# Loading the first stack of queries and keys head by head, with a semaphore for each head

**Profiler page.** How to read it: one execution, slowest core, us unless ns; L and a number is a source line. 1 busy time by engine, 2 the same in 40 slices (tenths; PEclk the granted TensorE clock), 3 DMA queues, 4 the chain that set the end, 5 groups by cost and what they waited for, 6 DMA issues and landing times. The chain is left out here.

```text
span 1274.1 us, 21111 instructions
## 1 busy us (share of the span) xinstructions
PE 1119.9 (88%) x6374; PEld 655.1 (51%) x6374; DVE 813.9 (64%) x1537; ACT 633.5 (50%) x1320; POOL 577.5 (45%) x589
## 2 busy tenths in 40 slices
PE   5989999999999976888897986997999998999965
PEld 2532222222222224455653664466889876877854
DVE  4799999999999837564455667895333332222246
ACT  1247777777777753545123442322555554444462
POOL 2003437764543563776321102477444367554511
PEclk9889999999999988999898988998999999999988
DMA  7751421312310022000000002101888888887887
GB/s 196 177 149 27 101 43 26 65 31 40 62 13 9 14 74 104 1 1 1 3 1 1 1 1 101 34 24 47 233 240 245 227 248 245 258 256 246 260 256 251
DMA packets 123694, 137.39 MB, mean 108 GB/s; under 512 B 47062, under 2 KB 98998, under 8 KB 122047
## 3 DMA queue, kind: packets, MB, share of 16 engines
q1 hardware_dynamic: 114367, 110.87, 33.2%
q0 software_dynamic: 9216, 25.18, 6.1%
HBM read 109.06 MB, written 24.12 MB: 105 GB/s over the span
## 5 line engine op out<-in xcount | busy, mean ns | idle before, releaser
L515 ACT ACTIVATE l_ret_store<-attn_st 128x512 f32<-128x512 f32 x512 | 280.1, 598 | 102.6 <-PE attn_st L422 92.5
L539 DVE TENSOR_REDUCE attn_neg<-attn_mx 128x8 f32<-128x1024 f32 x256 | 298.7, 1202 | 20.6 <-PE attn_mx L402 20.4
L2036 DVE SCALAR_TENSOR_TENSOR exp_sums<-exp_y_ps,moe_mask,exp_sums 128x256 f32 x159 | 77.0, 484 | 204.7 <-PE exp_y_ps L1947 98.3
L1938 PE MATMUL exp_h_ps<-keep_prod,moe_w 128*88 128x128 f32 x1272 | 170.4, 277 | 8.6 <-DMA moe_w<-in_w 4.9
L402 PE MATMUL attn_mx<-attn_k_st,attn_q_st 96*128 96x512 bf16 x512 | 154.1, 386 | 26.0 <-DVE attn_neg L539 14.5
L422 PE MATMUL attn_st<-attn_q_st,attn_k_st 128*128 128x512 bf16 x512 | 173.8, 384 | 2.8 <-ACT l_ret_store L515 2.1
L1938 PEld LDWEIGHTS exp_h_ps<-keep_prod,moe_w 128*88 128x88 f32 x1272 | 146.9, 158 | 28.0 <-DMA moe_w<-in_w 14.4
L434 PE MATMUL attn_o<-l_ret_store,l_ret_tab 128*32 128x512 f32 x1024 | 136.4, 605 | 0.8 <-ACT l_ret_store L515 0.8
L1900 POOL DMA_INDIRECT y_rows<-exp_sums,moe_dst_i x96 | 93.4, 973 | 83.4 <-DVE exp_sums L2036 75.1
L422 PEld LDWEIGHTS attn_st<-attn_q_st,attn_k_st 128*128 128x128 bf16 x512 | 48.2, 97 | 155.5 <-ACT l_ret_store L515 114.3
L1992 ACT ACTIVATE moe_ht<-exp_h_ps 88x256 f32<-88x256 f32 x159 | 60.4, 380 | 100.5 <-PE exp_h_ps L1938 100.4
(11 more groups left out here) (317 smaller groups left out, 1899.1 us busy)
## 6 DMA issues: line engine op xcount, KB each, us to landing
moe_w<-in_w SPq DMA_DIRECT2D x254, 176.0 KB
keep_prod<-in_w SPq DMA_DIRECT2D x64, 176.0 KB
exp_tiles<-y_rows SPq DMA_DIRECT2D x11, 768.0 KB, 10.5
parts<-l0b_front SPq DMA_DIRECT2D x32, 192.0 KB, 2.8
attn_q_st<-parts SPq DMA_DIRECT2D x48, 128.0 KB, 7.5
l_ret_tab<-in_tables SPq DMA_DIRECT2D x4, 1024.0 KB
exp_sums<-y_rows SPq DMA_DIRECT2D x5, 768.0 KB, 10.4
attn_k_st<-parts SPq DMA_DIRECT2D x8, 384.0 KB, 5.1
```

Of the source, the lines that this page charges most:

```text
L515: act.activation(probs[s % 2][:, h], st_ps[n % BANKS][:], ACT.Exp, scale=SCALE0).then_inc(exp_done, 1)
L539: dve.tensor_reduce(neg[m % 2][:, i], mx_ps[slot["score", n] % 2][:].rearrange("p (j k) -> p j k", k=P), AX.X, ALU.max, negate=True).then_ ...
L1938: mm = pe.matmul(h_ps[b % 2][0:HALF, j * P:(j + 1) * P], w1[n][:, k, j], xt[b % XB][:, 0, k], start=(k == 0), stop=(k == KT - 1))
L2036: dve.scalar_tensor_tensor(out=sums[:, bass.ds(at, 1)], in0=y_ps[b % 2][:, 0:E].unsqueeze(1), scalar=mask[:, b:b + 1], in1=sums[:, bass.ds ...
```

**Starting point.**

- time, median of 3 runs: 1276.39 us (1274.42 to 1276.42)
- the profiled execution's own time: 1277.06 us
- its span: 1274.1 us
- mean granted TensorE clock: 0.956 of full speed
- TensorE matmuls (PE) busy: 1119.9 us, 88%
- VectorE (DVE) busy: 813.9 us, 64%
- ScalarE (ACT) busy: 633.5 us, 50%
- GpSimd (POOL) busy: 577.5 us, 45%
- DMA, mean over the span: 108 GB/s

**Computes.**

```python
qkv = (x @ w_qkv.T).reshape(B, S, 3, H, D)
q, k, v = jnp.moveaxis(qkv, 2, 0)            # B=2, S=1024, H=16, D=16
# for every block j of 128 keys:
s = jnp.einsum('bhnqd,bhkd->bhnqk', qb, k_j) * scale
m_ij = jnp.max(s, axis=-1, keepdims=True)
p = jnp.exp(s - m_ij)
l_ij = jnp.sum(p, axis=-1, keepdims=True)
# running maximum, running sum and output are updated with m_ij, l_ij and p @ v_j
...
x = _layernorm(x + out @ w_out.T + b_out)
```

**Change tried.** The first stack is loaded in 36 DMAs instead of nine: for each of the four heads, three for its keys and six for its queries, all nine on the head's own semaphore. The bytes are the same. The score tiles of the first unit are made, and reduced, head by head with the four query tiles inside, where before the heads were inside, and the first tile of each head waits for that head's semaphore. All later stacks are loaded as before; the counts of their semaphores are adapted to the first stack's no longer using one.

```diff
--- before.py
+++ after.py
@@ -116,6 +116,7 @@
         saved = [sem(f"saved{i}") for i in range(SLOTS)]
         v_done, v_kept = sem("v_done"), sem("v_kept")
         stack = [sem(f"stack{i}") for i in range(BUFS)]
+        head_in = [sem(f"head_in{h}") for h in range(G0)]
         marked = sem("marked")
         scored, maxed = sem("scored"), sem("maxed")
         neg_chain, neg_split, neg_turned, neg_out = (sem(n) for n in (
@@ -164,6 +165,15 @@
             if s % KTS == 5 and s // KTS + 1 < UNITS:
                 claim("neg", s // KTS + 1)
 
+        def tile_of(n):
+
+            m, i = n // NB, n % NB
+            return (m, i) if m else (m, i % QT * G0 + i // QT)
+
+        def stacks_in(g):
+
+            return 16 * LOADS * (g // BUFS + (1 if g % BUFS else 0))
+
         block = ctx.enter_context(nc.Block())
 
         @block.sync
@@ -176,6 +186,18 @@
                     sp.dma_start(a["parts"][2 * (2 * b + half) + p, qk, :, :, cc * CH:(cc + 1) * CH]
                                  .rearrange("a r t -> r a t"),
                                  parts[64 * p:64 * p + 64, n % SLOTS]).then_inc(saved[n % SLOTS], 16)
+
+            def load_heads():
+                for n in range(4):
+                    sp.wait_ge(saved[n % SLOTS], 32 * saves[n])
+                for h in range(G0):
+                    for j, count in RUNS:
+                        qp, kp = PAIRS[j]
+                        sp.dma_start(k_st[0][D0 * j:D0 * (j + count), h], a["parts"][0, 1, kp:kp + count].rearrange(
+                            "a (d h) t -> h (a d) t", h=G0)[h]).then_inc(head_in[h], 16)
+                    for j, (qp, kp) in enumerate(PAIRS):
+                        sp.dma_start(q_st[0][D0 * j:D0 * (j + 1), h], a["parts"][0, 0, qp].rearrange(
+                            "(d h) t -> h d t", h=G0)[h]).then_inc(head_in[h], 16)
 
             def load_stack(g):
                 for n in range(4 * (g // 2), 4 * (g // 2) + 4):
@@ -220,7 +242,7 @@
             for n in range(len(blocks)):
                 save(n)
                 if n == 4:
-                    load_stack(0)
+                    load_heads()
                 if n == EARLY - 1:
                     sp.wait_ge(ready, 1 + PARTS)
                     sp.dma_start(k_st[0][STACK:P, 1:G0], k_st[0][STACK:P, 0:1].to_broadcast([P - STACK, G0 - 1, SEQ])
@@ -257,7 +279,7 @@
                     sp.dma_start(f["s_down"], a["s_down"].partition_broadcast(P)).then_inc(small_in, 16)
             sp.wait_ge(small_in, 64)
             for i in range(BUFS):
-                sp.wait_ge(stack[i], 16 * LOADS * len(range(i, GROUPS, BUFS)))
+                sp.wait_ge(stack[i], stacks_in(max(range(i, GROUPS, BUFS))))
 
         @block.gpsimd
         def _(pool):
@@ -391,11 +413,13 @@
 
             def score(n):
 
-                m, i = n // NB, n % NB
+                m, i = tile_of(n)
                 g, c = m // QC, m % QC
                 qt, h = i // G0, i % G0
-                if i == 0 and c == 0:
-                    pe.wait_ge(stack[g % BUFS], 16 * LOADS * (g // BUFS + 1))
+                if m == 0 and qt == 0:
+                    pe.wait_ge(head_in[h], 16 * LOADS)
+                if g and i == 0 and c == 0:
+                    pe.wait_ge(stack[g % BUFS], stacks_in(g))
                 bank = free_slot(slot["score", n])
                 q = q_st[g % BUFS][0:STACK, h, c * CH + qt * P:c * CH + (qt + 1) * P]
                 for half in range(2):
```

**Effect.** The edit hardly moved the run time (-0.49%).

| | before | after |
|---|---|---|
| time, median of 13 runs each | 1272.5 us (1269.45 to 1276.42) | 1268.18 us (1260.77 to 1270.97) |
| ratio, 95% interval | | 0.9951 (0.9934 to 0.9968) |
| the profiled execution's own time | 1277.06 us | 1268.77 us |
| its span | 1274.1 us | 1267.0 us |
| mean granted TensorE clock | 0.956 | 0.959 |

The kernel became faster, by about half a per cent. The ratio taken on the 13-run median is 1272.5 x (1 - 0.9951) = 6.2 us less, with an interval of 4.1 to 8.4 us. It is not the quotient of the two medians, which lie 4.3 us apart (0.9966, inside the same interval).

What follows compares the result with a forecast made beforehand. The prediction took the kernel, where the change acts, to be bound by the first stack's arrival. It removed 5.8 us of PE's wait: 1276.4 - 5.8 = 1270.6, given as 1270.7 us, range 1268.0 to 1274.3 us.

Steps and rivals of the forecast that it cites:

- the cost per issue would stay: On SyncE, each first-stack load would still take 0.43 to 0.46 us to issue, so head 0's nine are out at about 27.1 us.
- the prediction's way to the other side: First-stack loads cost about 1 us each; head 0 at about 34 us, saves 15 us late, about 1280 us; slower: chance 0.04.
- the prediction's reason for its long landing: Before the change, scores start 7.9 us after the first stack's last issue, since 1.5 MB have to land.
- head 0 would be in at 29.2 us: Head 0's 0.39 MB, issued by about 27.1 us, would land in about 2 us at 201 GB/s.
- the term of 5.8 us in the forecast: PE's wait before the first scores would shorten by 35.0 - 29.2 = 5.8 us.
- the first four scores need head 0 alone: At the first unit's start; heads 1 to 3 land at about 33, 37, 42 us, needed from about 38, 46, 55.
- SyncE's longer occupation would be harmless: SyncE issues until about 39.3 us instead of 27.1; second stack issued about 48 us, save backlog gone before 65 us.
- everything behind would be moved as a block: All work after the first scores, chained to them by semaphores, should start 5.8 us earlier.
- the rounds are paced by VectorE: From 35.0 us on, rounds of two scores and one block follow every 4.3 us, paced by DVE, without waiting for transfers.
- the clock would give nothing more: TensorE's clock, 0.58 in the 5.8 us after the wait, would fall in a shorter pause too, adding no gain.
- the level from which 5.8 us were taken: The time of the whole kernel before the change, taken as 1276.4 us.

**Why the prediction was right in its mechanism and off in its level.**

**The cause of the gain.** TensorE stood idle from the end of the eighth projection until the first stack of queries and keys was in, because the first score waited for nine loads of four heads. With head 0's nine loads on a semaphore of their own, and its four tiles made first, that wait fell from 11.32 to 4.95 us. Counted from the first load's issue, the first score came after 5.60 instead of 11.96 us, 6.36 us sooner. The kernel took 0.9951 of its former time (0.9934 to 0.9968), which is 6.2 us less (4.1 to 8.4).

**That the cost per issue would stay.** The prediction took 0.43 to 0.46 us for an issue, whatever its size. Nine issues took 4.08 us when a query load carried 128 KB and 4.07 us when it carried 32 KB, so the prediction's way to the other side, 1 us for a small load, did not come (at that price 36 issues take 36 us instead of 16.3, so what stands behind them would come some 20 us late, not 15 as it says). What fell is the time from issue to landing of a query load, from a median of 7.4 us to 1.8 us: before, the DMA engines were busy throughout (share 1.03), after, less than half (0.47). Before, they were not moving the stack alone: 201 GB/s over the 11.3 us are 2.3 MB, and the stack is 1.5 MB. SyncE issued saves and copies right behind it, so the prediction's reason for its long landing, the 1.5 MB, is only a part. The Trainium skill, page "DMA: Bandwidth & Descriptors", section "Rules for kernel authors", advises to coalesce many small transfers, as under 64 KB one pays mostly overhead. For the whole stack the runs agree: in 36 pieces of 32 to 96 KB, awaited together, it let the scores start 18.12 us after the first issue instead of 11.96, and the kernel took 1.0064 of the former time. For the first piece, which is what TensorE waits for, they go the other way: the nine small loads of head 0 let the scores start after 5.60 us.

**That head 0 would be in at 29.2 us.** TensorE started on it at 28.30 us. The load was issued 0.36 us sooner than in the profile before, and the scores began 1.53 us after the end of head 0's last issue, where about 2 us had been taken from its bytes and the rate of the full queue. So the term of 5.8 us in the forecast was somewhat small: counted from the first issue it was 6.36 us in the trace.

**That both parts are needed.** The prediction leaned on the new order with the sentence that the first four scores need head 0 alone, and that heads 1 to 3 come before their turn. With the new order alone and the nine loads as before, the kernel took 1275.09 us, ratio 0.9998. With the separate loads and the old order it took 1272.56 us, ratio 0.9986 (0.9968 to 1.0003): its first score started just as early, at 27.83 us, but PE then waited for heads 1 and 3, 10.66 us in all, and the transpose of the first maxima was, counted from the first issue, 0.67 us later than in the kernel before. The two parts together brought it 6.70 us earlier. The gain belongs to the pair.

**That SyncE's longer occupation would be harmless.** It was. The second stack was issued at 51.09 us, not about 48, and TensorE waited for no load of this stage but head 0's. The backlog of saves was gone before 65 us, as forecast: the save issued at 61.53 us had waited 0.7 us for its block, and the next one waited 3.1 us. With heads 1 to 3 loaded in nine issues instead of 27 (18 loads in all), the sixth block's save was issued 8.8 us sooner and the second stack 10.1 us sooner; the kernel took 1268.43 us, and the ratio was 0.9945 (0.9925 to 0.9965), no measurable difference from 0.9951.

**That everything behind would be moved as a block.** It was: from the second round of scores to the transpose of the first unit's maxima it took 32.58 us after and 32.59 us before, and at the end of attention the kernel was 7.27 us ahead (460.43 for 467.70 us). When the first score was held back until all heads were in, the transpose moved by 12.72 us for a start that moved by 12.52 us, and the kernel took 1281.85 us.

**That the rounds are paced by VectorE.** The prediction reads the rounds of 4.3 us so, and this is wrong. In the kernel before, over six rounds:

```profile
core 0: us, PE busy (x) PEld busy (x) DVE busy (x) ACT busy (x) POOL busy (x), PEclk, DMA share, GB/s
46.02:71.89 25.87, 25.87 (x98) 16.00 (x97) 24.46 (x31) 8.19 (x18) 0.78 (x3) 1.00 0.69 153
```

TensorE has no idle time there, and VectorE, busy for 24.46 of the 25.87 us, waits a little for ScalarE in each round, which waits for TensorE. So TensorE sets the pace. The sum does not change by this: an engine without idle time carries an earlier start through in full, but by this reading a cheaper reduce on VectorE would not shorten these rounds.

**That the clock would give nothing more.** The clock fell in the shorter pause too: over the first round of scores the granted clock was 0.67 after the wait of 4.95 us and 0.64 after the one of 11.32 us. That round got 0.33 us shorter (6.36 for 6.69 us); but with the new order alone, after a wait of 11.4 us, it took 6.40 us at 0.67, so this can't be ascribed to the change.

**The step that failed: the level from which 5.8 us were taken.** The sum was 1276.4 - 5.8 = 1270.6 (given as 1270.7), from three runs with a median of 1276.39 us. Thirteen runs of the same kernel have a median of 1272.5 us, and 35 have 1274.0 us, from 1269.16 to 1279.73 us. The three runs were a high sample: they are the three slowest of the 13. The predicted 1270.7 us is a ratio of 0.9955 on the old base, close to the measured 0.9951; on the median of 13 it is only 1.8 us of gain, less than half of the 4.3 us between the two medians. On that median the same 5.8 us would have given 1266.7 us. The measured 1268.18 us lies just above the lower end of the range, 1268.0 us. The range should have allowed for the scatter of the base, which is as large as the effect.

**What to carry to other kernels.**

Where an engine waits for a set of loads that share one semaphore, look at how much of the set its first instructions read. Give that piece its own semaphore, issue it first, and order the work so that the piece feeds it until the next one lands; either half alone was worth nothing measurable here. Beyond the first piece finer cuts brought nothing: 18 loads did as well as 36, and each issue costs SyncE 0.45 us.

**What the runs showed of the hardware.**

From the last weighing of attention to the mask of the expert part, the code is the same in all these kernels, and PE runs the same 1890 matmuls. Yet the stretch took 405.3 us in the kernel before, 405.4 in the kernel after, 405.2 with 18 loads, 408.1 with the first score held back until all heads were in and also with the new order alone, and 400.2 with the separate loads alone. The windows of that stretch, for the order alone:

```profile
core 0: us, PE busy (x) PEld busy (x) DVE busy (x) ACT busy (x) POOL busy (x), PEclk, DMA share, GB/s
466.80:874.90 408.10, 347.58 (x1890) 221.44 (x1891) 266.46 (x709) 139.09 (x246) 175.81 (x187) 0.91 0.08 27
```

and for the loads alone:

```profile
468.50:868.70 400.20, 340.30 (x1890) 216.66 (x1891) 267.18 (x710) 138.90 (x246) 176.00 (x187) 0.94 0.08 27
```

DVE, ACT and POOL are busy for the same time within 0.8 us. PE is busy for 7.3 us less, at a mean granted clock of 0.94 instead of 0.91, and its idle time is nearly the same (59.9 and 60.5 us). So the clock that TensorE is granted in these stages differs from run to run, and with it the stretch, by up to 8 us, more than the change itself.

Part of that came back behind the stretch. From the last weighing of attention to the end of the span it was 806.4 us in the kernel before, 806.6 after, 806.3 with 18 loads, 806.0 with the order alone and 805.7 with all heads awaited; why the later stages made up for the slower ones is not shown. So the 7.3 us gained at the end of attention reached the end of the span (7.1 us). Only with the separate loads alone was it 798.5 us. That kernel was 8.1 us behind the changed one at the end of attention (468.49 for 460.43 us), and yet its span is the same 1267.0 us. An effect of half a per cent is read from the events around it and from many runs, not from one span.
